# Sorting the edges of nine iterations by table row and gathering their low tiles during the prelude

### What is the reference?

```python
def rgcn_layer(x, W, b, src, dst, edge_type):
    xt = einsum('ni,rio->rno', x, W)                 # a table of 8 x 6250 rows
    msg = relu(xt[edge_type, src] + b)               # one table row for each edge
    return segment_sum(msg, dst, num_segments=6250)  # dst is sorted in the inputs used
...
h = rgcn_layer(layernorm(x), W0, b0, src, dst, edge_type)
x = x + rgcn_layer(h, W1, b1, src, dst, edge_type)
x = x + ffn(layernorm(x))
```

### Which lines change?

The edges of the first nine iterations (18 groups of 16 tiles) are sorted on VectorE, within each partition and group, by table row: the key is the row times 128 plus the destination column. The sort is a bitonic network of ten phases, spread over the blocks 16 to 24 of the prelude. After it the tile of rank 0 of a group holds the lowest rows. For the ranks 0 to 10, `BLOCKS_BY_RANK` names a number of stored table blocks; if a row lies beyond its bound, a flag selects the general path. GpSimd gathers, once that many blocks are stored, the ranks 0 to 10 of iteration 0, and the ranks 0 to 3 (one quad of each half) of the next eight iterations. These 64 tiles go to a new buffer `stage` (two iterations) and to blocks of `res` whose x has been normalised (six iterations). x is loaded into those blocks again later, by 12 transfers between the table stores of layer 1. Layer 2 gathers 16 tiles of its first iteration once 47 of its 49 blocks are stored. The folding of the slice weights moves from ahead of layer 1 to behind its iteration 0.

```diff
+FREE_STAGED = 2
+KEPT_STAGED = 6
+BLOCKS_BY_RANK = (32, 35, 38, 41, 41, 43, 45, 46, 47, 48, 48)
...
@@ sync
-                with sp.Fori(0, tab_blocks - 1) as n:
+                with sp.Fori(0, staged + 2) as n:
+                    store_table(n + tab_blocks, n, 0, table2)
+                for h in range(HALVES):
+                    sp.wait_ge(s_used[h * half_quads], staged + 2)
+                for i in range(12):
+                    n = staged + 2 + i
+                    load_x(1 + 4 * i, 5 + 4 * i, s_x_again)
+                    store_table(n + tab_blocks, n, 0, table2)
+                with sp.Fori(staged + 14, tab_blocks - 1) as n:
                     store_table(n + tab_blocks, n, 0, table2)
...
@@ gpsimd
+            def first_gather(table, stored, h, t):
+
+                q = h * half_quads + t // QUAD
+                if t < ranks:
+                    column = t * sorted_groups + h if t < QUAD else \
+                        sorted_groups * QUAD + (t - QUAD) * HALVES + h
+                    rows = early_row[:, column:column + 1]
+                else:
+                    rows = edge_row[:, h * TILES + t:h * TILES + t + 1]
+                gather_rows(messages[:, h * TILES + t, :], table[0:stored * P * rels, :] if stored else table,
+                            rows, s_gathered[q])
...
+            pool.wait_ge(s_sorted, 1)
+            for t, stored in enumerate(BLOCKS_BY_RANK):
+                pool.wait_ge(s_stored[0], 16 * ((stored + 1) // 2))
+                pool.wait_ge(s_stored[1], 16 * (stored // 2))
+                for h in range(HALVES):
+                    first_gather(table1, stored, h, t)
+                if t < QUAD:
+                    for n in range(HALVES * staged):
+                        k, h = divmod(n, HALVES)
+                        if k < FREE_STAGED:
+                            target = staged_at(stage_flat, FREE_STAGED, k, h, t)
+                        else:
+                            slot = t * KEPT_STAGED * HALVES + (n - FREE_STAGED * HALVES)
+                            pool.wait_ge(s_xn, slot + 2)
+                            target = staged_at(res_slots, KEPT_STAGED, k - FREE_STAGED, h, t)
+                        column = t * sorted_groups + HALVES + n
+                        gather_rows(target, table1[0:stored * P * rels, :], early_row[:, column:column + 1], s_early)
             pool.wait_ge(s_zero_row_stored, 32)
             for s in range(2):
                 pool.wait_ge(s_stored[s], 16 * stores1[s])
+            for h in range(HALVES):
+                for t in range(ranks, TILES):
+                    first_gather(table1, None, h, t)
             with pool.If(general == 0):
-                with pool.Fori(0, iters - 1) as i:
+                with pool.Fori(1, staged + 1) as i:
+                    gather_iteration(table1, i, first_quad=1)
+                with pool.Fori(staged + 1, iters - 1) as i:
                     gather_iteration(table1, i)
                 gather_iteration(table1, iters - 1, last=True)
+                stored = tab_blocks - 2
+                pool.wait_ge(s_stored[0], 16 * (stores1[0] + stored))
+                for h in range(HALVES):
+                    for t in range(2 * QUAD):
+                        ...
+                        first_gather(table2, stored, h, t)
                 pool.wait_ge(s_stored[0], 16 * stores_all)
+                for h in range(HALVES):
+                    for t in range(2 * QUAD, TILES):
+                        ...
+                        first_gather(table2, None, h, t)
...
@@ vector
+            def compare(source, target, length, apart):
+                ...
+                for low, high, to_low, to_high, (for_low, for_high) in runs:
+                    vec.tensor_tensor(to_low, low, high, for_low)
+                    last = vec.tensor_tensor(to_high, low, high, for_high)
+                step(last)
...
+            beside = {
+                16: (find_furthest,),
+                17: (make_keys,),
+                18: (lambda: compare(sort_a, sort_b, 2, 1), lambda: compare(sort_b, sort_a, 4, 2)),
+                19: (lambda: compare(sort_a, sort_b, 4, 1), lambda: compare(sort_b, sort_a, 8, 4)),
+                20: (lambda: compare(sort_a, sort_b, 8, 2), lambda: compare(sort_b, sort_a, 8, 1)),
+                21: (lambda: compare(sort_a, sort_b, 16, 8), lambda: compare(sort_b, sort_a, 16, 4)),
+                22: (lambda: compare(sort_a, sort_b, 16, 2), lambda: compare(sort_b, sort_a, 16, 1)),
+                23: (split_keys,),
+                24: (bound_early_rows,),
+            }
+            for n in range(10, 26):
+                table1_block(n, n % 2, n // 2)
+                for work in beside.get(n, ()):
+                    work()
...
                 combine_second(0, carry)
                 prepare(1, 1, 1)
                 dve.sem_inc(s_h, 1)
+                fold_slices()
...
@@ tensor, sum_half
-                    pe.wait_ge(s_gathered[q], (i + 1) * (16 * QUAD) - short)
+                    if early and j == 0:
+                        pe.wait_ge(s_early, 16 * staged_tiles)
+                    else:
+                        if j == 0:
+                            short += staged_before * (16 * QUAD)
+                        pe.wait_ge(s_gathered[q], (i + 1) * (16 * QUAD) - short)
                     for t in range(j * QUAD, (j + 1) * QUAD):
                         if t in tiles:
-                            last = mm(ps_sum[h][:, 0:dim], onehot[:, h, t, :], messages[:, h * TILES + t, :],
+                            source = early(h, t) if early and j == 0 else messages[:, h * TILES + t, :]
+                            last = mm(ps_sum[h][:, 0:dim], onehot[:, h, t, :], source,
                                       start=(t == 0), stop=(t == tiles[-1]))
```

More of the change, by code:

```diff
@@ L98, in build_program @@
     assert blocks == iters + 1 and tab_blocks == iters and blocks % 2 == 0 and tail_rows <= OFFSET
+    staged = FREE_STAGED + KEPT_STAGED
+    sorted_groups = HALVES * (staged + 1)
+    sorted_edges = sorted_groups * TILES
+    staged_tiles = HALVES * staged * QUAD
+    ranks = len(BLOCKS_BY_RANK)
+    early_tiles = sorted_groups * QUAD + HALVES * (ranks - QUAD)
+    assert HALVES * KEPT_STAGED * QUAD == blocks - 2 and sorted_groups <= full_groups
+    assert tab_blocks * P * rels * P <= 1 << 24
     assert pairs == banks == 4 and head * 2 == P
@@ L151, in build_program @@
         dst_now = sb("dst_now", [P, TILES])
+        stage = sb("stage", [P, HALVES * FREE_STAGED * QUAD, dim])
+        early_row = sb("early_row", [P, early_tiles], I32)
+        given_row = sb("given_row", [P, sorted_edges], I32)
+        row_bound = sb("row_bound", [P, ranks])
         zero_tile = sb("zero_tile", [P, dim + 1])
@@ L209, in build_program @@
         spare = onehot[:, :, :, :].rearrange("p a t c -> p (a t c)")
+        distance = spare[:, 0:groups * TILES]
+        sort_a, sort_b = (spare[:, 1600 + n * sorted_edges:1600 + (n + 1) * sorted_edges] for n in range(2))
+        beyond = spare[:, 2400:2400 + early_tiles]
+        beyond_max = spare[:, 2500:2501]
         main = Ffn(x2[:, :], xn2[:, :], logits[:, :], slice_w[:, :], weights_t[:, :],
@@ L224, in build_program @@
         s_late = sem("s_late")
+        s_x_again = sem("s_x_again")
         s_w0 = [sem(f"s_w0_{c}") for c in range(banks)]
@@ L239, in build_program @@
         s_lists = sem("s_lists")
+        s_bounds = sem("s_bounds")
+        s_sorted = sem("s_sorted")
+        s_early = sem("s_early")
         s_furthest = sem("s_furthest")
@@ L316, in res_at, with staged_at @@
             return at(res_flat, k, dim)
+        res_slots = res[:, 1:blocks - 1, :].rearrange("p k d -> p (k d)")
+        stage_flat = stage[:, :, :].rearrange("p k d -> p (k d)")
+        def staged_at(slots_flat, iterations, k, h, t):
+            return at(slots_flat, k * HALVES + (t * iterations * HALVES + h), dim)
         def table_rows(table, k):
@@ L495, in _ @@
             real = slice(0, groups * TILES)
-            wrap = slice(iters * slots, (iters + 1) * slots)
             pool.wait_ge(s_pool_const, 9)
             step(pool.tensor_copy(group_base[:, :], group_base_i[:, :]))
+            for r, bound in enumerate(BLOCKS_BY_RANK):
+                pool.memset(row_bound[:, r:r + 1], float(bound * P * rels - 1)).then_inc(s_bounds, 1)
             pool.wait_ge(s_edges, 16 * 12)
@@ L505, in _ @@
                                     group_base[:, :].unsqueeze(2).to_broadcast([P, groups, TILES]), ALU.subtract))
[L507 to L511, removed]
+            step(pool.tensor_scalar(distance, edge_col[:, real], (P - 1) / 2, None, ALU.subtract))
+            step(pool.tensor_tensor(distance, distance, distance, ALU.mult))
             pool.sem_inc(s_lists, 1)
@@ L516, in _, with gather_rows, gather_iteration @@
             pool.sem_inc(s_flag, 1)
+            def gather_rows(target, table, rows, semaphore):
```

(136 more changed lines are left out.)

9 lines of the change are left out of this document (7 added, 2 removed).

### Where does the old version spend its time?

The page is one execution under the profiler, slowest core; times in us unless marked ns, Lnnn a source line. Parts: engine busy times, 40 slices in busy tenths (PEclk is TensorE's granted clock), DMA queues, the critical chain, the costliest instruction groups (busy, mean ns, idle before and its releaser), DMA issues.

```text
span 4462.0 us, 33313 instructions
## 1 busy us (share of the span) xinstructions
PE 3116.9 (70%) x9533; PEld 2067.6 (46%) x9533; DVE 1316.0 (29%) x2428; ACT 519.7 (12%) x941; POOL 2988.1 (67%) x3150
## 2 busy tenths in 40 slices
PE   8996777667666777667765666666666666666669
PEld 3444444444444444444443444444444444444447
DVE  6663222222222222222222323233332323233332
ACT  3441000000000000000000101111110101111110
POOL 2004777777777777777766777777777777777750
PEclk9998888888888888888888888888887888888889
DMA  8334444444444444444443333333333333333335
GB/s 225 141 150 144 133 133 124 133 133 133 133 124 133 133 133 133 124 133 133 133 124 105 111 109 112 112 112 110 111 111 111 112 110 111 112 112 109 111 94 166
DMA packets 237106, 560.66 MB, mean 126 GB/s; under 512 B 93433, under 2 KB 110945, under 8 KB 224802
## 3 DMA queue, kind: packets, MB, share of 16 engines
q0 software_dynamic: 150048, 409.93, 32.0%
q1 hardware_dynamic: 79998, 144.14, 9.0%
q10 hardware_dynamic: 7044, 6.40, 0.4%
HBM read 437.97 MB, written 122.28 MB: 126 GB/s over the span
## 4 chain that ended last, share of the span: by engine, by line
POOL 52%; issue 20%; PE 20%; DMA 5%; DVE 2%; POOLq 0%; DVEq 0%; ACT 0%; SPq 0%; ACTq 0%
POOL messages L519 52%; PE ps_q L1104 10%; PE ps_sum L1164 7%; DMA messages<-table,rows_now 5%; PE ps_q L1346 2%; DVE h_block L890 0%; DVE rows_now L816 0%; DVE h_block L896 0%; DVE carry L898 0%; PE ps_tr L1090 0%; POOLq L305 0%; PE ps_q L1209 0%; DMA bias<-in_L_gnn_b 0%; DVEq L816 0%; DVE xn L756 0%
## 5 line engine op out<-in xcount | busy, mean ns | idle before, releaser
L519 POOL DMA_INDIRECT messages<-table,rows_now x3126 | 2963.1, 948 | 998.8 <-issue 953.7
L1164 PE MATMUL ps_sum<-messages,onehot 128*128 128x256 f32 x6252 | 2057.1, 489 | 1235.0 <-DMA messages<-table,rows_now 1230.4
L1164 PEld LDWEIGHTS ps_sum<-messages,onehot 128*128 128x128 f32 x6252 | 1456.8, 243 | 1800.9 <-DMA messages<-table,rows_now 1322.6
L1104 PE MATMUL ps_q<-w_rel,x_t 128*128 128x512 f32 x1568 | 700.4, 600 | 0.6 <-ACT x_t L575 0.6
L766 DVE TENSOR_TENSOR table_out<-ps_q,bias 128x512 f32<-128x512 f32 x392 | 266.3, 689 | 668.9 <-PE ps_q L1104 668.9
L1104 PEld LDWEIGHTS ps_q<-w_rel,x_t 128*128 128x128 f32 x1568 | 302.6, 196 | 340.2 <-issue 333.7
L890 DVE TENSOR_TENSOR h_block<-ps_sum,carry 128x256 f32<-128x256 f32 x98 | 41.6, 425 | 1412.7 <-PE ps_sum L1164 1412.7
L817 DVE TENSOR_TENSOR onehot<-ps_tr,edge_col 128x2048 f32<-128x2048 f32 x194 | 444.5, 2291 | 0.0
L590 ACT ACTIVATE table_out<-table_out 128x512 f32<-128x512 f32 x392 | 246.2, 628 | 666.3 <-DVE table_out L766 666.3
L896 DVE TENSOR_TENSOR h_block<-h_block,ps_sum 64x256 f32<-64x256 f32 x98 | 41.6, 424 | 775.4 <-PE ps_sum L1164 775.4
L575 ACT ACTIVATE x_t<-ps_x 128x192 f32<-128x192 f32 x97 | 26.9, 277 | 1340.1 <-PE ps_x L1090 1340.1
(11 more groups left out here) (161 smaller groups left out, 994.1 us busy)
## 6 DMA issues: line engine op xcount, KB each, us to landing
table<-table_out SPq DMA_DIRECT2D x96, 1024.0 KB, 4.2
messages<-table,rows_now POOLq DMA_INDIRECT x3126, 2.7
w_rel<-slice_weights_t SPq DMA_DIRECT2D x50, 256.0 KB, 3.7
slice_weights_t<-weights_t SPq DMA_DIRECT2D x49, 256.0 KB, 2.2
out<-table_out ACTq DMA_DIRECT2D x48, 128.0 KB, 3.3
res<-in_x SPq DMA_DIRECT2D x3, 1536.0 KB, 9.5
w_rel<-in_L_gnn_W SPq DMA_DIRECT2D x16, 256.0 KB, 4.8
table<-table_out SPq DMA_DIRECT2D x4, 512.0 KB, 2.6
```

Of the source, the lines that this page charges most:

```text
L519: pool.indirect_dma_start(out=messages[:, slot, :], out_offset=None, in_=table, in_offset=bass.IndirectOffsetOnAxis(ap=rows_now[:, half, t ...
L1104: last = mm(ps_q[c][:, :], x_t[:, slot, k * P:(k + 1) * P], w_rel[:, k, c * bank:(c + 1) * bank], start=(k == 0), stop=(k == 1))
L1164: last = mm(ps_sum[h][:, 0:dim], onehot[:, h, t, :], messages[:, h * TILES + t, :], start=(t == 0), stop=(t == tiles[-1]))
```

### How long did it take before?

| | |
|---|---|
| time, median of 3 runs | 4463.5 us (4459.65 to 4463.87) |
| profiled execution: its own time, its span | 4464.85 us, 4462.0 us |
| busy share of TensorE, VectorE, ScalarE, GpSimd | 70%, 29%, 12%, 67% |
| mean granted TensorE clock | 0.844 |
| chain that ended last: GpSimd's gathers | 52% of the span |
| first gather of layer 1 starts at | 376.94 us |

### What was predicted before the run?

The prediction took both graph layers to run at the pace at which GpSimd issues gathers, 1.25 us apart. Its terms: 4463.5 - 107.5 - 20 + 13 + 3 = 4352 us, range 4337 to 4380 us.

### Faster or slower?

Run time went down by 2.4%.

The changed kernel takes 4353.5 us (median of 4 runs, 4350.87 to 4356.7), the kernel before 4463.26 us over all its runs of that session: a ratio of 0.9756, 95% interval 0.9739 to 0.9773, 109.8 us less.

The account below looks back on a forecast made before the run.

Parts of the forecast that it names:

- Layer 1, 86 gathers less, 107.5 us: Layer 1: issuing 86 gathers during the prelude, where GpSimd is idle, takes out 107.5 us at 1.25 us each.
- Between the layers, 20 us: Between the layers: 16 gathers of layer 2 fit into GpSimd's 22.51 us of idle time, another 20 us less.
- The shortened iterations of 30 us do not become bound by TensorE: Eight layer 1 iterations: shrunk from 32 to 24 gathers, 30 us, they still have room for TensorE's 28 us.
- Early gathers done by the end of the table, "nearly all": Prelude: early gathers become possible from stored block 32, about 120 us before the table ends, enough for nearly all.
- The feared hold-up of the table stores: Prelude: early gathers delay stores and VectorE by 4 us or more in each of 17 blocks; with TensorE-bound iterations 4480 us; slower 0.03.
- The work of the sort on VectorE, 13 us: Prelude: about 32 comparisons and a dozen other VectorE operations delay TensorE almost one for one, adding about 13 us.
- Iteration 1 starting 3 us late for the folding of the weights: Layer 1: perhaps 3 us lost where the folding of the weights now stands between iterations 0 and 1.

### Why was the prediction right, and where a term was off?

It said 4352 us, with 4337 to 4380 us as the range; measured were 4353.5 us. The main cause of the 109.8 us: gathers moved from stretches in which GpSimd's issue set the pace to stretches in which GpSimd was idle, at 1.25 us for each gather and no change in what one costs.

- Layer 1, 86 gathers less, 107.5 us. Right. With the 64 gathers of eight iterations put back into their iterations, the kernel took 4433.45 us, and the changed kernel 4354.55 us on the same chip: 78.9 us, where 64 x 1.25 is 80. The other 22 gathers, all of iteration 0, were not put back by themselves; with them alone issued early the last gather of layer 1 came 10.7 us earlier than before, although the table ended 15.2 us later, and one wait was 2.2 us longer than usual: 28.1 us, where 22 x 1.25 is 27.5. In the changed kernel the last gather of layer 1 comes 89.0 us earlier, although the first one after the table comes 15.1 us later, which is 104.1 us: the 107.5 us less the 3.4 us that one wait was longer than usual.
- Between the layers, 20 us. Right: GpSimd's idle time fell from 22.51 to 2.22 us, and with those 16 gathers made to wait for the whole table again the last gather came 22.3 us later, of which 0.7 us stood already at the end of layer 1.
- The shortened iterations of 30 us do not become bound by TensorE. Right: TensorE was busy for 22.6 to 25.1 us of each 30 between 460 and 640 us, less than the 28 us that were reckoned with, and GpSimd's gathers follow one another at 1.25 us.
- Early gathers done by the end of the table, "nearly all". All but the last were: it started at 390.02 us, 0.3 us behind the landing of the last store. The feared hold-up of the table stores, which could have turned the change into a loss, was 0.3 us over nine blocks: 7.13 us for each beside the early gathers, 7.10 us with all gathers in their old places.
- The work of the sort on VectorE, 13 us, passed on to TensorE one for one. The mechanism was right and the size 2 us too high. Over the nine blocks VectorE's last bias additions come 12.4 us later than at 7.10 us for each block (147.08 to 223.35 us less nine times 7.10); 1.8 us of that is the search for the furthest edge, which cost the kernel before 1.6 us at another block. So the sort costs about 10.6 us. With the search and the sort between the bias additions, where VectorE waits for TensorE, the table ended 12.2 us earlier.
- A term was missing. The prelude grew by 15.0 us, not 13. Of this, 4.4 us came with two copies of 0.21 us that left GpSimd: between 86 and 109 us GpSimd runs six operations of 2.8 to 4.2 us, some of VectorE's operations are held up beside them, and without the copies all six follow one another. One normalisation then took 3.10 + 1.03 us in two operations of usually 0.16 and 0.41 us, and TensorE waited 6.05 us, where in the kernel before it waited 2.50 and 0.46 us at two blocks. That is 3.1 us; the rest is the block behind that wait, whose 16 matmuls took 8.23 us instead of 6.87 us, with a granted clock of 0.58 between 106 and 110 us, where it was 1.00 behind the wait of 2.50 us in the kernel before. With the two copies put back the table ended 4.7 us earlier. The prediction looked at what VectorE gained in work, and not at what GpSimd lost.
- Iteration 1 starting 3 us late for the folding of the weights. The size was right, the reason was not. GpSimd waited 3.69 us, 3.4 us more than usual, for the row numbers of iteration 1, and those for the first sums of iteration 0, whose last gather took 5.59 us in the chain of waits, where 2.7 us is the median; the DMA engines were 92% busy between 390 and 405 us, with 2 MB of layer 2's weights that are loaded there. The folding came afterwards, and GpSimd did not wait for it here. That the weights are the reason was not tried. In two of the variants, the one with 16 waiting gathers and the one with the sort between the bias additions, GpSimd idled once more, for 1.40 and 1.16 us at the start of iteration 2, right behind sums that had waited for the folding; so it may have cost about 1 us there.

The terms, as measured in the two profiles: 15.1 - 107.5 + 3.4 - 20.3 = -109.3 us, as the second iteration of layer 2 shows it (-109.2); 3.1 us more that the profile's span lost lie in layer 2 (1.0, not explained here) and behind its last gather (2.1). The latter is the last group of 400 matmuls, 86.61 us instead of 88.96 us; as a variant with the same code there took 88.78 us, it is no gain of the change. The errors of the terms, -2.4 for the sort and +4.4 for the copies among them, nearly cancelled; that the forecast came within 2 us of the measured time is in part luck.

With the gathers put back and the sort kept, the kernel was 14 to 15 us slower than before (4489.7 against 4475.0 us in that session), and a gather still took 948 ns: the sort has no value of its own.

### What carries over to other kernels?

Where one engine issues at a fixed pace and sets the end, look for stretches in which it idles for its data, and move into them whatever its data allow; here each gather was worth its full pitch of 1.25 us, as the shortened stretches still waited for that engine, which the busy time of the next one told in advance. Work added to an engine with time to spare (VectorE of the kernel before was busy for 62 us between 100 and 200 us) was nearly free or fully paid according to its place: put it into a wait that it has anyway, not into the chain that another engine waits for. An operation taken off one engine can cost time on its neighbour, as the two copies did, so read the timeline around every operation that goes.

### What did the runs show of the hardware?

Some VectorE operations were held up for nearly the whole length of a GpSimd operation: beside GpSimd operations of 2.9 to 4.2 us, VectorE's `xn` took 3.90 us instead of 0.41 us, and two of its 128x1 operations 2.92 and 3.10 us instead of 0.2 us. Others were not: a bias addition took its usual 0.69 us and the statistics of a block their 0.42 us while a GpSimd operation of 4.2 us ran. The Trainium skill, "SBUF — State Buffer", section "Who interferes with whom", says that the two share one pair of ports, which is locked and not divided; the traces agree for most of these operations, which end within 0.2 us of the GpSimd operation, while the one of 3.10 us ended 0.9 us ahead of it. Two GpSimd copies of 0.21 us between the long operations were enough to let VectorE finish, and saved 4.7 us.

In six stretches of 30 us within the short iterations the granted clock was 0.89 to 1.00, in four stretches of 40 us of the kernel before, at like places, 0.76 to 0.88. TensorE was busy for 22.6 to 25.1 us of the former and 27.2 to 30.8 us of the latter, with about 86 instructions in each. Two later stretches of 40 us of the changed kernel itself show 0.88 and 0.83, with 27.2 and 28.2 us busy. So in the shorter iterations TensorE did the same work in less busy time, at a higher granted clock, and was not crowded; what raised the clock was not tried.
